# Low parts of six weight units by an accumulating DMA, in a two-layer graph network block on one core

## What was changed

Units 3 to 8 get their low parts in another way. ScalarE writes the high part, then from the same raw chunk the negated, rounded value (Copy with scale -1) into `wt_lo`. When all four chunks of a unit are so written, GpSimd issues one DMA that reads the unit again from HBM and adds it onto `wt_lo`, which gives raw - high. TensorE waits for that DMA as a whole (16 counts) where it had waited for a unit's or a chunk's subtractions. A raw buffer is loaded again when both of ScalarE's passes are done. ScalarE splits unit 5 before unit 4, its last two chunks ahead of the first hidden block.

```diff
+    BY_DMA = tuple(range(RAW, UNITS))          # RAW = 3, UNITS = 9
...
+        minus_hi_done = [sem(f"minus_hi_done{u}") for u in range(UNITS)]
...
+        def lo_count(u, parts):
+            return 16 if u in BY_DMA else parts
...
                     sp.wait_ge(hi_done[u - RAW], DT)
-                    sp.wait_ge(lo_done[u - RAW], DT)
+                    if u - RAW in BY_DMA:
+                        sp.wait_ge(minus_hi_done[u - RAW], DT)
+                    else:
+                        sp.wait_ge(lo_done[u - RAW], DT)
                 sp.dma_start(raw[:, u % RAW], unit_dram(u)).then_inc(unit_in[u], 16)
...
             for u in (3, 5, 4, *range(6, UNITS)):
-                for c in range(DT):
-                    split_lo(u, c)
+                pool.wait_ge(minus_hi_done[u], DT)
+                nc.gpsimd.dma_start(wt_lo[:, slot[u]], unit_dram(u), accum_op=ALU.add).then_inc(lo_done[u], 16)
...
                 nc.scalar.activation(wt_hi[:, slot[u], c, :], raw[:, u % RAW, c, :], ACT.Copy).then_inc(hi_done[u], 1)
+                if u in BY_DMA:
+                    nc.scalar.activation(wt_lo[:, slot[u], c, :], raw[:, u % RAW, c, :], ACT.Copy,
+                                         scale=-1.0).then_inc(minus_hi_done[u], 1)
...
             for c in range(2):
-                split_hi(4, c)
+                split_hi(5, c)
             for i, c in enumerate(AGG_ORDER[:-1]):
...
-            for c in range(2):
+            for c in range(2, DT):
                 split_hi(5, c)
...
                 if j == 0:
-                    for c in range(2, DT):
-                        split_hi(5, c)
+                    for c in range(2):
+                        split_hi(4, c)
                 if j == 1:
                     for c in range(2, DT):
                         split_hi(4, c)
...
             def hidden(j):
-                pe.wait_ge(lo_done[1 + j // PER], DT)
+                pe.wait_ge(lo_done[1 + j // PER], lo_count(1 + j // PER, DT))
...
-                pe.wait_ge(lo_done[1 + UPM + j // PER], j % PER + 1)
+                pe.wait_ge(lo_done[1 + UPM + j // PER], lo_count(1 + UPM + j // PER, j % PER + 1))
```

## What the kernel has to compute

```python
def reference(x, src, dst, W, b, dw, W1, b1, W2, b2):      # x [256, 512], 4352 edges
    h = relu(layernorm(x))
    h = h @ W + b                                          # W [512, 512]
    adj = min(1, counts of (src, dst) and (dst, src)) + I; adj /= rows' sums
    out, cur = dw[0] * h, h
    for i in range(3):
        cur = adj @ cur
        out = out + dw[i + 1] * cur
    x = x + relu(out)
    h = relu(layernorm(x))
    z = relu(gcn(h, W1, b1))                               # W1 [512, 2048]
    z = gcn(z, W2, b2)                                     # W2 [2048, 512]
    return x + z / max(norm of z over groups of 64, 1e-12)

def gcn(x, W, b):                                          # edges of 256 nodes, and a loop at every node
    return segment_sum(x[src] * dinv[src] * dinv[dst], dst) @ W + b
```

## Where the time went without the edit

| | |
|---|---|
| time, median of 3 runs | 109.73 us (109.54 to 110.17) |
| span of the profiled execution | 107.2 us |
| PE busy | 88.8 us, 83% |
| DVE busy | 81.5 us, 76% |
| POOL busy | 66.4 us, 62%; 51.1 us of it low parts (L319) |
| ACT busy | 44.1 us, 41%; 20.5 us of it high parts (L384) |
| chain that ended last | PE 53%, DVE 32%, POOL 6%, issue 5% |
| matmuls without a gap, in the chain | 47.43 us from 50.09 us on (L781) |
| granted TensorE clock, 44 to 50 us and 50 to 54 us | 0.50 and 0.52 of full speed |
| granted TensorE clock, 54 to 96 us | 1.00 |

### One profiled run, no edit

The page is one execution under the profiler, slowest core; times in us unless marked ns, Lnnn a source line. Parts: engine busy times, 40 slices in busy tenths (PEclk is TensorE's granted clock), DMA queues, the critical chain, the costliest instruction groups (busy, mean ns, idle before and its releaser), DMA issues.

```text
span 107.2 us, 1599 instructions
## 1 busy us (share of the span) xinstructions
PE 88.8 (83%) x567; PEld 74.7 (70%) x567; DVE 81.5 (76%) x130; ACT 44.1 (41%) x88; POOL 66.4 (62%) x60
## 2 busy tenths in 40 slices
PE   6869995839999697279999999999999999999000
PEld 4535783426886375166999999999999999999000
DVE  0597999998989997998928999969996222226890
ACT  1603679201959473152566551187411111116500
POOL 7475599993999935990669999899991000000050
PEclk9999999999999999655599999999999999999955
DMA  3699910191018166004600005970000000000014
GB/s 32 151 361 403 387 55 0 21 329 47 0 6 317 71 130 261 0 0 149 251 0 0 0 0 193 309 287 2 0 0 0 6 0 0 0 0 0 0 49 147
DMA packets 6091, 10.63 MB, mean 99 GB/s; under 512 B 690, under 2 KB 1218, under 8 KB 6084
## 3 DMA queue, kind: packets, MB, share of 16 engines
q1 hardware_dynamic: 5794, 10.51, 29.3%
q10 hardware_dynamic: 290, 0.02, 0.2%
HBM read 10.01 MB, written 0.52 MB: 98 GB/s over the span
## 4 chain that ended last, share of the span: by engine, by line
PE 53%; DVE 32%; POOL 6%; issue 5%; ACT 1%; DVEq 0%; POOLq 0%
PE bank L781 49%; DVE onehots L533 12%; POOL column L301 3%; PE bank L997 2%; PE bank L862 2%; DVE b_lo L612 2%; DVE work L617 2%; DVE poly_lo L624 2%; POOL rstd L314 1%; DVE temp L656 1%; DVE temp L759 1%; DVE node_lo L664 1%; DVE scale L645 1%; POOL rstd L362 1%; DVE stats L541 1%
## 5 line engine op out<-in xcount | busy, mean ns | idle before, releaser
L319 POOL TENSOR_TENSOR wt_lo<-raw,wt_hi 128x512 fp32r<-128x512 f32 x35 | 51.1, 1492 | 7.7 <-ACT wt_hi L384 7.7
L384 ACT ACTIVATE wt_hi<-raw 128x512 fp32r<-128x512 f32 x36 | 20.5, 619 | 4.9 <-DMA raw<-in_L_gnn_W 4.9
L705 DVE CAST z_hi<-z_sb 128x256 fp32r<-128x256 f32 x16 | 13.0, 811 | 12.4 <-ACT z_sb L475 12.4
L781 PE MATMUL bank<-feat_hi,wt_hi 128*128 128x256 f32 x64 | 17.7, 303 | 0.0
L781 PE MATMUL bank<-feat_hi,wt_lo 128*128 128x256 f32 x64 | 17.4, 300 | 0.0
L533 DVE TENSOR_TENSOR onehots<-edge_b,column 128x2048 bf16<-128x2048 bf16 (+1 forms) x10 | 16.4, 1691 | 0.2
L475 ACT ACTIVATE z_sb<-bank,bias 128x256 f32<-128x256 f32 x16 | 7.5, 472 | 20.9 <-PE bank L781 20.9
L707 DVE TENSOR_TENSOR z_lo<-z_sb,z_hi 128x256 fp32r<-128x256 f32 x16 | 15.6, 974 | 0.6
L781 PE MATMUL bank<-wt_hi,z_lo 128*128 128x256 f32 (+1 forms) x48 | 15.4, 320 | 0.0
L781 PE MATMUL bank<-wt_hi,z_hi 128*128 128x256 f32 (+1 forms) x48 | 15.3, 319 | 0.0
L781 PE MATMUL bank<-wt_lo,z_hi 128*128 128x256 f32 (+1 forms) x48 | 15.2, 317 | 0.0
(11 more groups left out here) (138 smaller groups left out, 131.5 us busy)
## 6 DMA issues: line engine op xcount, KB each, us to landing
raw<-in_L_gnn_W SPq DMA_DIRECT2D x9, 1024.0 KB, 6.1
x_sb<-in_x SPq DMA_DIRECT2D x2, 256.0 KB, 4.4
out<-work SPq DMA_DIRECT2D x4, 128.0 KB, 1.8
edge_i<-in_dst ACTq DMA_DIRECT2D x1, 17.0 KB, 1.8
edge_i<-in_src SPq DMA_DIRECT2D x1, 17.0 KB, 2.0
dw_sb<-_L_gnn_diffusion_weights ACTq DMA_DIRECT2D x1, 2.0 KB, 4.2
temp<-in_L_gnn_b ACTq DMA_DIRECT2D x1, 2.0 KB
bias_rows<-in_L_gnn_b SPq DMA_DIRECT2D x1, 8.0 KB, 10.9
```

The costliest lines, as they stand in the source:

```text
L319: nc.gpsimd.tensor_tensor(wt_lo[:, slot[u], c, :], raw[:, u % RAW, c, :], wt_hi[:, slot[u], c, :].bitcast(F32), ALU.subtract).then_inc(lo_ ...
L384: nc.scalar.activation(wt_hi[:, slot[u], c, :], raw[:, u % RAW, c, :], ACT.Copy).then_inc(hi_done[u], 1)
L705: nc.vector.tensor_copy(z_hi[:, j % ZR, :], z_sb[:, j % ZR, :]).then_inc(z_hi_done, 1)
L781: last = nc.tensor.matmul(bank, stationary, moving, start=start and i == 0, stop=stop and i == len(terms) - 1, skip_group_check=skip_group ...
```

## Expected

The prediction took TensorE to bound the kernel, never waiting from 50 us to the hidden layer's end. It summed 109.7 + 2 + 2 + 4.6 + 1 = 119.3 us, said 118 for possible overlap, range 111 to 125.

## Measured

The edit cost 12.2% of the run time.

The changed kernel takes 123.32 us, the median of 4 runs (122.06 to 124.56), against 109.89 us for the kernel before (now the median of 4, 109.54 to 110.17): a ratio of 1.122, 95% interval 1.112 to 1.132. Medians here are over all executions, while a ratio leaves out those more than 1.5% above the fastest of their kernel. The profiled execution has a span of 121.0 us against 107.2.

What follows compares the result with a forecast made beforehand.

Steps and rivals of the forecast that it cites:

- VectorE is relieved and the hidden layer starts 4 us earlier: Before the hidden layer: without GpSimd's subtractions of the fourth unit, VectorE is quicker and TensorE's stream starts near 46 us.
- ScalarE's doubled passes end at 50.3 us for unit 5: Unit 5, first of W2: its last two chunks follow the aggregate's high parts, then four passes of 0.57 us, ending at 50.3.
- An adding DMA lands 7.5 us after the last pass, so the first projection starts 2 us later than before: First projection, ready at 52 us: unit 5's whole 1 MB add lands near 58, against a start of 56.12 before.
- TensorE's clock falls behind each wait, 2 us and 1 us: Hidden layer: half clock costs 2 us after 6 us idle at the first projection, perhaps 1 us after unit 6's wait.
- A wait of 4.6 us at unit 6: After the first projection: unit 6's passes end at 8.5 us, its DMA lands at 16, TensorE needs it at 11.4.
- The terms may overlap, so 118 in place of their sum of 119.3: Whole kernel: with a quicker DMA the added losses may overlap, so 118 us is forecast rather than 119.3.
- Units 7 and 8 have room: Later units of the hidden layer: units 7 and 8 have room; the sum includes no wait for them.
- The other side, 106.5 us, if an add lands in under 4 us: Rival: a quick add makes both waits small, VectorE's 4 us stay, the clock holds: 106.5 us; chance of faster 0.10.

## Review

### Why the prediction was right, and which of its terms were too small

The main cause of the 12% is that TensorE waits twice for a low part that an adding DMA brings about 9 us after ScalarE's last pass: 8.42 us ahead of the first projection (unit 5) and 6.19 us ahead of the fifth (unit 6), and about 2 us more behind each, while its clock is granted at 0.5. Less the 5.05 us by which TensorE came earlier to the first projection, that is the 13.8 us of difference in span. It is shown by leaving out the adding DMAs of these two units alone, with ScalarE's extra passes kept: 106.7 us, 2.2% under the kernel before (interval 1.1 to 3.2%), and no wait for weights. The addition is about half of it: with all six DMAs in place but overwriting in place of adding, the kernel took 115.2 us (one run), 6.3 us over the kernel before in place of 13.4, with waits of 4.95 and 3.12 us.

The prediction said 118 us (111 to 125), slower; it was 123.3. It had the path right and three sizes too small, the delay of the first projection by 1.4 us, the wait at unit 6 by 1.6 and the second loss of clock by 1.25, and it took off 1.3 us for an overlap that did not come. Point by point:

- **VectorE is relieved and the hidden layer starts 4 us earlier.** Right: it starts 3.64 us earlier, with the scale at 0.16 us in place of 1.23 and a pair of low parts at 0.76 in place of 1.83. With the clock at 0.96 instead of 0.52 in that stretch, TensorE is ready for the first projection at 51.07 us, 5.05 us before its old start. The section "Who interferes with whom" of the Trainium skill's page "SBUF — State Buffer" says that a VectorE instruction with two SBUF inputs contends with a GpSimd instruction that reads SBUF; the trace agrees for the scale and the low parts. The pass for temp, which reads one tensor and small per-row values, was slow too: 1.49 us before, 0.70 after.
- **ScalarE's doubled passes end at 50.3 us for unit 5.** Right: 49.83 us. Passes of 0.62 us followed one another every 0.52 us, where 0.57 was assumed. In the kernel without the two adds TensorE did not wait for them.
- **An adding DMA lands 7.5 us after the last pass, so the first projection starts 2 us later than before.** The mechanism was right, the size too small: it was issued 0.3 us after the pass and landed 9.22 us later, so the first projection came 3.37 us later. The 7.5 us were a plain load's 6.1 us with something added that no run showed. No load moved beside the bulk of this add: some 2.4 us passed from its issue until most of its bytes moved, and then 0.97 MB took 5.5 us. Run without the addition, the same DMA landed in 5.74 us, and the 6.29 MB held the DMA engines for 20.2 us against 36.5 with it. The section "The bandwidth ceiling: the fold count and why AG ≠ RS ≠ AR" of the Trainium skill's page "Collectives: The Full Stack" says of collectives between four ranks that a ReduceScatter runs at about half the rate of an AllGather because the add needs two source reads. This DMA is no collective; its ratio of 1.8 is close to that, and no run here shows whether a second read is the reason.
- **TensorE's clock falls behind each wait, 2 us and 1 us.** Right for the first, too small for the second, 1.98 us and 2.25 us: after a wait of 6.19 us the loss was as large as after one of 8.42 us. The granted clock was 0.51 and 0.50 for the 4 us behind each.
- **A wait of 4.6 us at unit 6.** Right in kind, 6.19 us. The landing was too small again, 8.86 us after an issue 0.3 us behind the last pass, against 7.5. Two other errors nearly cancelled, which was luck: ScalarE's passes for unit 6 ended 10.3 us after the first projection and not 8.5, and TensorE needed them 13.4 us after it and not 11.4, as the half clock had slowed it.
- **The terms may overlap, so 118 in place of their sum of 119.3.** Wrong: they did not overlap, 3.37 + 1.98 + 6.19 + 2.25 us make the whole 13.8 us.
- **Units 7 and 8 have room.** Right in this kernel, where two long waits come first; it did not hold in every kernel in which a wait was taken away. With unit 5 subtracted on GpSimd again, unit 6's add took 14.3 us behind unit 4's and beside the loads of units 7 and 8, the wait at unit 6 grew from 6.2 to 12.0 us, and the kernel still took 120.7 us. With adds by chunk and unit 6's ahead of unit 4's, the kernel took 115.5 us and it was unit 7 that TensorE waited 5.0 us for. The prediction had priced each DMA alone.
- **The other side, 106.5 us, if an add lands in under 4 us.** No add of a whole unit did so in any run (8.7 us at the least); but the kernel without the two adds took 106.7 us. How much of that gain is VectorE's and how much the clock's is open: from 46 to 51 us the profiled execution of that kernel had its clock at 1.00, the kernel before at 0.50.

How much each of the neighbours (unit 3's and 4's adds, the loads) holds up a given add stays open: with adds by chunk, only the order of units 4 and 6 was varied, and that took the landing of unit 6's first chunk from 16.8 to 8.3 us.

### What to carry to other kernels

Moving arithmetic from an engine to a DMA trades throughput for latency: date the consumer of each transfer, and compare it with the last producer plus the landing of the whole transfer, not with the busy time saved. An adding DMA should be priced at nearly twice the DMA engine time of a plain one (1.8 times here), and all transfers of the stretch should be summed, since removing one wait brings the next consumer forward into the same queue. Where TensorE is the bound, the clock behind a wait has its price too: about 2 us behind a wait of 6.2 us here.

### What was not expected of the hardware

- A 1 MB DMA that adds held the DMA engines 1.8 times as long as the same DMA that overwrites, and the two that TensorE waited for took 8.9 and 9.2 us to land against 5.8 and 5.7 us; GpSimd was also busy longer with its issue, 1.27 to 1.49 us against 0.74 to 0.95.
- Issued on one queue behind two adds of 1 MB, with two loads in flight on the other queue, a 256 KB add took 16.8 us where the first on the idle queue took 4.1 us.
- Loads issued by SyncE were slow beside adds on GpSimd's queue, though the queues differ. Units 7 and 8 are loaded by two DMAs of 1 MB issued about 0.5 us apart. The first landed in 9.5 to 13.3 us in the three kernels in which adds were moving at its issue (5.2 us in the kernel before), the second in 13.3 to 20.5 us in all six kernels with adds (8.7 us in the kernel before).
- With units 5 and 6 subtracted on GpSimd again, one VectorE subtraction of 128x256 (0.42 us elsewhere) took 5.54 us: it lasted through all four of GpSimd's subtractions of a unit (5.29 us), where such a pass had taken 1.4 us beside GpSimd's subtractions in the kernel before. Why it lasted so long is open. TensorE waited 1.8 us for it, most of the 2.7 us by which that kernel came earlier to the first projection, and the kernel took 110.3 us, the same as the kernel before.
- The half clock behind a wait cost the same after 6.2 and after 8.4 us of idleness (2.25 and 1.98 us).
